# The steps of an attention and expert layer, issued in another order

### What does this kernel compute?

```python
def layer0(x, ctx):                      # 16 heads of width 64, ctx has 64 rows a sequence
    n = x * rsqrt(mean(x * x) + 1e-6) * norm_w
    q, k, v = heads(n @ wq), heads(ctx @ wk), heads(ctx @ wv)
    return x + merge(softmax(q @ k.T) @ v) @ wo

def layer1(x, ctx):                      # 16 heads of width 8
    x = ln1(x + attn(x, x, x, causal=True))
    x = ln2(x + attn(x, ctx, ctx, causal=False))
    p = softmax(x @ router_w + router_b)             # 8 experts
    topw, topi = top_k(p, 2)
    comb = scatter(topi, softmax(topw))
    h = gelu(x @ w1[e] + b1[e])                      # 128 -> 512, for every expert e
    return ln3(x + sum_e comb[:, e] * (h @ w2[e] + b2[e]))
```

### Which lines change?

Before, a table gave each kind of step a time within its part and each group of each part a start; the list was the steps sorted by the sum, so that all groups had the same order within a part. Now the list is written out, one entry for each step, as kind, group and index. Both lists hold the same steps, and the code of no step is touched.

```diff
-TIMES = """
-KK.0@0 KK.1@1742 LR@3316 LN@5687 KV.0@5838 KV.1@6773 LX@7267 LS.0@9060 LS.1@9425 LE.0@9580 LE.1@10053
...
-WS.0@0 WS.1@10 WS.2@20 WS.3@12074 WS.4@17816 WS.5@28929 WS.6@31439 WS.7@42463
+
+STEPS = """
+FW0 KK0 LR0 LN0 KV0 LX0 LR1 KK0.1 KV0.1 KV1 LN1 LS0 LE0 LS0.1 KK2 LE0.1 LP0 LP0.1 KV1.1 WS0 WS0.1 KK2.1 LX1 LT0
+LS1 LT0.1 LV0 LV0.1 LE1 LP1 LR2 SP0 SQ0 SF0 LS1.1 LE1.1 SY0 KV2 KV2.1 LT1 LN2 LX2 LR3 LP1.1 LV1 LN3 SM0 SM0.1
...
+WS0.7 SV2.1 RL0 SE2.3 LS5.1 SV2.2 SV2.3 LE5 RE0 RT0 RG0 RD0 SQ3 SF3 MU0 SO2 MU0.1 RC0 LV4.1 RB0 CM1 LP5 LE5.1
+LP5.1 ST2 MD0 CM1.1 SY3 MU0.2 MD0.1 SM3 CX1 CZ1 SM3.1 MU0.3 SM3.2 KV6 SM3.3 LT5 SM3.4 KV6.1 SM3.5 MD0.2 CE1 SX3
...
+KV7.1 RT1 CV2.1 SZ4 SE4 CP3 LP6.1 MD0.7 SE4.1 CO2 RG1 SV4 RD1 CQ3 SE4.2 LT6.1 RC1 SV4.1 SE4.3 CF3 RB1 CY3 CT2
...
+LT7.1 RT2 CN3 SQ6 SF6 SY6 RG2 MU1.6 CM4 RD2 MU1.7 LV7 MD1.6 CM4.1 MD1.7 RX3 SO5 MU2 RC2 CX4 CZ4 SM6 RB2 SM6.1
...
+CV4.1 MD2.3 CP5 RD3 SE6.1 CO4 LV7.1 SV6 CT4 SE6.2 SV6.1 CQ5 CF5 SE6.3 MU2.4 SV6.2 RC3 MU2.5 SV6.3 CW4 MD2.4 SP7
...
+RD7 MU7 RC7 MN5 MD6.7 RB7 MO5 MN6 MO6 MU7.1 MD7 MU7.2 MD7.1 MU7.3 MD7.2 MU7.4 MD7.3 MU7.5 MD7.4 MU7.6 MD7.5
+MU7.7 MD7.6 MD7.7 MN7 MO7
 """
 
-START = {"L": [3919, 9193, 14316, 20545, 25809, 31642, 36716, 46897],
...
 def pipeline():
-
-    timed = []
-    for entry in TIMES.split():
-        step, time = entry.split("@")
-        kind, _, index = step.partition(".")
-        for g, start in enumerate(START[PART[kind[0]]]):
-            if kind != "KK" or g % 2 == 0:
-                timed.append((start + int(time), len(timed), (kind, g, int(index or 0))))
-    first = [("LR", 0, 0), ("FW", 0, 0)]
-    return first + [step for _, _, step in sorted(timed) if step not in first]
+    out = []
+    for step in STEPS.split():
+        group, _, index = step[2:].partition(".")
+        out.append((step[:2], int(group), int(index or 0)))
+    return out
```

More of the change, by code:

```diff
@@ L63 @@
          "RX": 1, "RL": 1, "RC": 1, "RB": 1, "MD": 1}
-TIMES = """
-KK.0@0 KK.1@1742 LR@3316 LN@5687 KV.0@5838 KV.1@6773 LX@7267 LS.0@9060 LS.1@9425 LE.0@9580 LE.1@10053
[L71 to L79, removed]
-WS.0@0 WS.1@10 WS.2@20 WS.3@12074 WS.4@17816 WS.5@28929 WS.6@31439 WS.7@42463
-"""
-START = {"L": [3919, 9193, 14316, 20545, 25809, 31642, 36716, 46897],
[4 rows of a table removed]
-PART = {"K": "L", "L": "L", "S": "S", "C": "C", "R": "M", "M": "M", "W": "W"}
@@ new lines @@
+LS1 LT0.1 LV0 LV0.1 LE1 LP1 LR2 SP0 SQ0 SF0 LS1.1 LE1.1 SY0 KV2 KV2.1 LT1 LN2 LX2 LR3 LP1.1 LV1 LN3 SM0 SM0.1
+SM0.2 SM0.3 SM0.4 LT1.1 SM0.5 SX0 LX3 LR4 LS2 SZ0 LV1.1 LE2 LS2.1 LN4 SE0 KV3 KV3.1 SE0.1 LP2 SP1 SV0 SE0.2 LX4
+WS0.2 WS0.3 SV0.1 SE0.3 LE2.1 KK4 LR5 SV0.2 LP2.1 LT2 SV0.3 LS3 SQ1 SF1 KK4.1 SO0 LE3 LP3 LT2.1 LS3.1 LN5 ST0
+LV2 SW0 LT3 SY1 LV2.1 SM1 LE3.1 SP2 SM1.1 SM1.2 SM1.3 SM1.4 SM1.5 LV3 SX1 SZ1 SN0 LX5 KV4 KV4.1 LP3.1 CP0 CQ0
+CF0 WS0.4 SE1 SE1.1 LR6 WS0.5 LT3.1 SV1 LN6 SE1.2 SV1.1 SE1.3 CY0 CM0 SV1.2 CM0.1 SV1.3 CX0 WS0.6 SO1 SQ2 SF2
@@ new lines @@
+LS4 LS4.1 LX6 ST1 LE4 KK6 LV3.1 KV5 KK6.1 LP4 SW1 CZ0 CE0 LE4.1 SY2 SM2 KV5.1 SM2.1 CE0.1 SM2.2 CV0 SP3 SM2.3
+SM2.4 CV0.1 SM2.5 CO0 LT4 SX2 LP4.1 CT0 SN1 LV4 CW0 LS5 CP1 SZ2 SE2 CN0 CQ1 CF1 SE2.1 LT4.1 CY1 SV2 RX0 SE2.2
+WS0.7 SV2.1 RL0 SE2.3 LS5.1 SV2.2 SV2.3 LE5 RE0 RT0 RG0 RD0 SQ3 SF3 MU0 SO2 MU0.1 RC0 LV4.1 RB0 CM1 LP5 LE5.1
+LP5.1 ST2 MD0 CM1.1 SY3 MU0.2 MD0.1 SM3 CX1 CZ1 SM3.1 MU0.3 SM3.2 KV6 SM3.3 LT5 SM3.4 KV6.1 SM3.5 MD0.2 CE1 SX3
+SZ3 LT5.1 SW2 LS6 CV1 CE1.1 LV5 CV1.1 SN2 SE3 CO1 LS6.1 LE6 SP4 CT1 SE3.1 SV3 MD0.3 LE6.1 CW1 SE3.2 LV5.1 SV3.1
@@ new lines @@
+CP2 CN1 SE3.3 LP6 CQ2 CF2 CY2 MU0.4 MU0.5 SV3.2 SV3.3 LR7 LN7 SQ4 SF4 SY4 LT6 SO3 MD0.4 SP5 CM2 MU0.6 KV7 CM2.1
+MD0.5 RX1 MU0.7 CX2 RL1 RE1 SM4 LX7 SM4.1 SM4.2 SM4.3 SM4.4 SM4.5 CZ2 ST3 CE2 LV6 SX4 SW3 MD0.6 CV2 SN3 CE2.1
+KV7.1 RT1 CV2.1 SZ4 SE4 CP3 LP6.1 MD0.7 SE4.1 CO2 RG1 SV4 RD1 CQ3 SE4.2 LT6.1 RC1 SV4.1 SE4.3 CF3 RB1 CY3 CT2
+MU1 SV4.2 CW2 SV4.3 LS7 SQ5 SF5 SY5 MU1.1 CN2 CM3 LE7 MD1 SO4 MU1.2 MD1.1 CM3.1 RX2 MU1.3 MD1.2 CX3 CZ3 SM5
+SM5.1 SM5.2 MD1.3 SM5.3 ST4 SM5.4 SM5.5 MU1.4 SW4 MU1.5 SX5 LP7 SN4 CE3 CE3.1 RL2 MD1.4 LS7.1 RE2 CV3 SZ5 CV3.1
@@ new lines @@
+CP4 SE5 LE7.1 CO3 MD1.5 CT3 SE5.1 SV5 LP7.1 MN0 CQ4 SE5.2 LT7 CF4 CY4 SV5.1 SE5.3 CW3 LV6.1 SV5.2 SV5.3 SP6
+LT7.1 RT2 CN3 SQ6 SF6 SY6 RG2 MU1.6 CM4 RD2 MU1.7 LV7 MD1.6 CM4.1 MD1.7 RX3 SO5 MU2 RC2 CX4 CZ4 SM6 RB2 SM6.1
+RL3 MU2.1 RE3 SM6.2 MD2 SM6.3 CE4 SM6.4 ST5 SM6.5 CE4.1 MU2.2 SX6 MD2.1 RT3 CV4 MU2.3 SW5 MD2.2 SN5 RG3 SZ6 SE6
+CV4.1 MD2.3 CP5 RD3 SE6.1 CO4 LV7.1 SV6 CT4 SE6.2 SV6.1 CQ5 CF5 SE6.3 MU2.4 SV6.2 RC3 MU2.5 SV6.3 CW4 MD2.4 SP7
+CY5 SO6 SQ7 MU2.6 SF7 CM5 ST6 MD2.5 CM5.1 SY7 MU2.7 MD2.6 CX5 CZ5 MU3 MD2.7 RB3 MU3.1 CN4 SM7 MD3 RX4 MU3.2
@@ new lines @@
+SM7.1 SW6 CE5 MD3.1 CE5.1 SM7.2 CV5 SM7.3 CV5.1 SN6 MU3.3 CO5 MD3.2 SM7.4 CP6 SM7.5 CQ6 MU3.4 SX7 CF6 MD3.3 CT5
+MU3.5 RL4 RE4 MD3.4 CW5 RT4 SZ7 SE7 CN5 MU3.6 MD3.5 CY6 CM6 MU3.7 SV7 RG4 CM6.1 MD3.6 RX5 SE7.1 MU4 RD4 MD3.7
+RC4 MU4.1 RB4 SE7.2 MD4 RL5 RE5 MU4.2 MO0 MD4.1 SV7.1 MU4.3 CX6 SE7.3 MD4.2 RT5 RG5 SV7.2 RD5 MU4.4 MD4.3 SV7.3
+MN1 MU4.5 SO7 MD4.4 ST7 MU4.6 RC5 SW7 CZ6 CE6 MD4.5 CE6.1 MO1 MU4.7 RB5 MD4.6 CV6 MU5 MN2 CV6.1 SN7 MD4.7 CP7
+CQ7 CF7 CY7 MU5.1 MD5 CO6 MU5.2 MD5.1 MO2 CT6 MU5.3 MD5.2 CW6 MU5.4 CM7 MD5.3 CM7.1 MU5.5 MN3 MD5.4 CX7 CZ7
@@ new lines @@
+MU5.6 CN6 MD5.5 RX6 MU5.7 RL6 MD5.6 RE6 CE7 CE7.1 RT6 RG6 RD6 MU6 MD5.7 RC6 MU6.1 RB6 MO3 CV7 MD6 CV7.1 MU6.2
+CO7 MD6.1 MN4 MO4 CT7 MU6.3 MD6.2 CW7 CN7 MU6.4 MD6.3 MU6.5 MD6.4 RX7 MU6.6 RL7 RE7 MD6.5 RT7 RG7 MU6.7 MD6.6
+RD7 MU7 RC7 MN5 MD6.7 RB7 MO5 MN6 MO6 MU7.1 MD7 MU7.2 MD7.1 MU7.3 MD7.2 MU7.4 MD7.3 MU7.5 MD7.4 MU7.6 MD7.5
+MU7.7 MD7.6 MD7.7 MN7 MO7
+"""
+def pipeline():
+    out = []
[3 more added lines that the diff above has]
+    return out
```

### Where does the old version spend its time?

How to read it: one execution, slowest core, us unless ns; L and a number is a source line. 1 busy time by engine, 2 the same in 40 slices (tenths; PEclk the granted TensorE clock), 3 DMA queues, 4 the chain that set the end, 5 groups by cost and what they waited for, 6 DMA issues and landing times.

```text
span 563.1 us, 11121 instructions
## 1 busy us (share of the span) xinstructions
PE 510.2 (91%) x4336; PEld 425.3 (76%) x4336; DVE 418.7 (74%) x1041; ACT 278.9 (50%) x526; POOL 105.8 (19%) x126
## 2 busy tenths in 40 slices
PE   1988987989897999999998999999999989999895
PEld 1845755557575768997897889789788869989895
DVE  8699989788997878867688687778868676555433
ACT  1324424323551476458538745853873664464542
POOL 5313224220502211113003001300400220000000
PEclk9989999889997999999999999999999999999798
DMA  9930410141141113300430431143042102000000
GB/s 217 283 128 0 99 16 2 30 85 37 37 112 38 39 47 70 72 3 22 104 73 4 101 67 29 33 95 73 4 116 62 21 3 69 15 1 11 1 9 10
DMA packets 65075, 31.55 MB, mean 56 GB/s; under 512 B 15864, under 2 KB 62720, under 8 KB 65024
## 3 DMA queue, kind: packets, MB, share of 16 engines
q1 hardware_dynamic: 60832, 28.75, 21.1%
q10 hardware_dynamic: 4192, 2.10, 1.6%
HBM read 19.30 MB, written 11.53 MB: 55 GB/s over the span
## 4 chain that ended last, share of the span: by engine, by line
PE 59%; DVE 23%; issue 7%; DMA 7%; SPq 3%; ACT 1%; POOL 0%; ACTq 0%; POOLq 0%
PE small L806 31%; PE big L806 23%; PE small L853 3%; DMA ks<-k_d_S 3%; SPq L298 2%; DVE pr L554 2%; DMA pr<-wk_t 2%; DVE l0m L553 2%; DVE w_low L727 1%; PE big L991 1%; DVE l0s L560 1%; DMA k_d_S<-parts_s 1%; PE big L877 1%; DVE w_high L726 1%; DVE oT_s L531 1%
## 5 line engine op out<-in xcount | busy, mean ns | idle before, releaser
L487 ACT ACTIVATE hid<-big,b_sb 128x256 f32<-128x256 f32 x256 | 100.3, 474 | 79.0 <-PE big L806 78.7
L806 PE MATMUL small<-fold_w,hid 128*128 128x128 f32 x1024 | 127.9, 279 | 0.0
L806 PEld LDWEIGHTS small<-fold_w,hid 128*128 128x128 f32 x1024 | 121.0, 194 | 4.1 <-issue 2.4
L712 DVE SCALAR_TENSOR_TENSOR xs<-small,comb,xs 128x128 f32<-128x128 f32 x128 | 39.0, 346 | 56.5 <-PE small L806 56.3
L806 PE MATMUL big<-x_high,w_high 128*128 128x256 f32 x256 | 78.0, 305 | 0.0
L806 PE MATMUL big<-x_high,w_low 128*128 128x256 f32 x256 | 72.2, 282 | 0.0
L806 PE MATMUL big<-x_low,w_high 128*128 128x256 f32 x256 | 72.2, 282 | 0.0
L605 DVE TENSOR_REDUCE negm_s<-big 128x4 f32<-128x1024 f32 (+1 forms) x48 | 56.6, 1217 | 9.8 <-PE big L806 9.5
L463 ACT ACTIVATE pt<-big 128x768 f32<-128x768 f32 x64 | 48.4, 810 | 14.6 <-PE big L806 14.5
L400 POOL TENSOR_SCALAR_AFFINE_SELECT pt<-pt 128x512 f32<-128x512 f32 x64 | 41.3, 648 | 64.7 <-ACT pt L463 62.8
L806 PEld LDWEIGHTS big<-x_high,w_high 128*128 128x128 f32 x256 | 48.7, 190 | 4.1 <-issue 3.3
(11 more groups left out here) (182 smaller groups left out, 878.4 us busy)
## 6 DMA issues: line engine op xcount, KB each, us to landing
qs<-q_d_s SPq DMA_DIRECT2D x8, 384.0 KB, 4.5
ks<-k_d_S SPq DMA_DIRECT2D x16, 192.0 KB, 5.1
qc<-q_d_c SPq DMA_DIRECT2D x8, 384.0 KB, 4.0
hid<-w SPq DMA_DIRECT2D x2, 1024.0 KB, 9.0
q_d_s<-parts_s SPq DMA_DIRECT2D x8, 192.0 KB, 2.1
k_d_S<-parts_s SPq DMA_DIRECT2D x8, 192.0 KB, 2.2
q_d_c<-parts_c SPq DMA_DIRECT2D x8, 192.0 KB, 2.1
q_d_s<-parts_s SPq DMA_DIRECT2D x8, 128.0 KB, 2.1
```

The lines of the kernel that those rows point to most:

```text
L487: ins = nc.scalar.activation(hid[:, i % 2, c, :], big[m % NB][:, c * S:(c + 1) * S], ACT.Gelu, bias=b1_sb[:, i * FC + c:i * FC + c + 1])
L712: ins = nc.vector.scalar_tensor_tensor(xs[:, g * GT + t, :], small[n % NS][:, t * D:(t + 1) * D], comb[:, g * GT + t, e:e + 1], xs[:, g * ...
L806: return nc.tensor.matmul(out_, lhsT, rhs, start=start, stop=stop)
```

### How fast was the old version?

| | before |
|---|---|
| median of 3 runs | 562.1 us (561.23 to 564.28) |
| span of the profiled execution | 563.1 us |
| TensorE busy | 510.2 us (91%) |
| VectorE busy | 418.7 us (74%) |
| ScalarE busy | 278.9 us (50%) |
| GpSimd busy | 105.8 us (19%) |
| matmuls | 4336 |
| moved by DMA | 31.55 MB |

### What did the forecast say?

The prediction took TensorE as the limit for most of the span, with only idle time and clock able to change. Its terms summed as 562.1 - 4 - 2.5 - 2 - 1.5 = 552 us, range 539 to 566.

### What happened to the run time?

New time over old: 1.0707, so slower.

| | before | after |
|---|---|---|
| median of 3 runs | 562.1 us | 602.8 us (602.77 to 603.49) |
| span of the profiled execution | 563.1 us | 601.1 us |
| TensorE busy | 510.2 us | 522.1 us |
| TensorE idle (span less busy) | 52.9 us | 79.0 us |
| VectorE busy | 418.7 us | 426.4 us |

The new list is slower: 1.0707 times the time of before, with a 95% interval of 1.0645 to 1.077. The profiled spans differ by 38.0 us: TensorE is idle for 26.1 us more and busy for 11.9 us more, with the same 4336 matmuls.

What follows compares the result with a forecast made beforehand.

Steps and rivals of the forecast that it cites:

- VectorE has less attention work ahead of the experts: Between 50 and 200 us: about 11.7 us of VectorE score work comes later, so TensorE loses 2.5 us of idle time.
- Several steps now stand ahead of the router's transposition (RC) in groups 1 to 5: Router, groups 1 to 5: steps between RD and RC save 4 of 7.1 us of waits; groups 6 and 7 stay close.
- The splits of w1 are out of the way of the first normalization: Start of the kernel: w1 splits no longer stand ahead of the first normalization, a gain of 2 us.
- 1.5 us of clock come back as experts fill gaps: Between 100 and 200 us: granted clock of 0.94 and 0.93 costs some 6% of 89 us; 1.5 us return.
- The tail keeps its order: End of the kernel, last router and last experts: order unchanged, with no gain or loss in the sum.
- The way to slower that was named: Back-to-back score maxima await VectorE reductions freeing one of three buffers: 1 us per group, eight groups, 570 us; slower 0.24.

### Why was the prediction wrong?

The prediction was 552 us, faster with a chance of 0.61, in a range of 539 to 566 us; the time is 602.8 us.

The main cause of the slowdown is the round trip of queries and keys through DRAM. From their projection to the first score maximum pass about 16 us (15.9 us in a group of the kernel after), and the new list puts less other TensorE work into that time, 10.5 to 14.8 us in the self-attention, than the old one, which had 15.8 us in its later groups and little to spare. TensorE waits 17.7 + 11.7 = 29.4 us for stacked keys, where it waited 7.0 us, and after many of these waits its clock is at half for some us. When the load took what the group before had stored, and no longer depended on the group's own store, the new list took 572.5 us, 30.3 us less, and the old one 556.8 us, only 6.6 us less. So some 24 us of the 40.7 (30.3 - 6.6 = 23.7) come from this dependence, idle time and clock together. And when in the old list only the first maxima were moved up, to about the new list's distance, it took 596.1 us against 563.4 us.

- VectorE has less attention work ahead of the experts, so TensorE loses 2.5 us of idle time between 50 and 200 us: this is the step that failed. It counted the busy time of engines that moved, and not the distance in TensorE's work between a store to DRAM and the matmul that needs it back; the sum has no term for that round trip. The idle time in this stretch rose by 14.5 us, from 19.1 to 33.6. From 200 to 400 us, where the sum saw no loss, it rose by 14.5 us too, from 4.6 to 19.1. The first MD (the second matmul of an expert) did start 2 us earlier than before, at 209.9 us, and that brought no gain in time.
- Several steps now stand ahead of the router's transposition (RC) in groups 1 to 5, so 4 us of the 7.1 us of waits for the router's weights go: right in direction and too small, as 6.6 us went. The list was in part misread. In groups 1 to 4 three steps stood between RD, the router's step ahead of it, and RC before, not little more than one, and in group 4 only one does now. Groups 6 and 7, which were said to keep their spacing, got an expert's second matmul (MD5.7) between RD and RC, and MU6.7 and MD6.6 ahead of RD. Their waits fell from 1.13 to nothing and from 2.00 to 0.49 us, 2.6 us of the 6.6.
- The splits of w1 are out of the way of the first normalization, for 2 us: this much came true, as the first score matmul of layer 0 started at 29.70 us instead of 31.36 us, 1.7 us earlier. But a wait of 3.7 us for a normalized input (xn), which the old list didn't have, came at 59.65 us. TensorE's idle time in the first 50 us went from 15.7 to 16.2 us. And the splits stand elsewhere in VectorE's queue now: for a copy that stands right behind some of them TensorE waits 2.30 us, until 94.82 us.
- 1.5 us of clock come back as experts fill gaps: wrong in sign. The mean clock was 0.83 to 0.90 between 50 and 200 us, where it had been 0.93 to 0.99. With most waits for keys cut out of the new list, TensorE's busy time fell from 522.1 to 506.7 us for the same matmuls, at a mean clock of 0.981 instead of 0.951.
- The tail keeps its order: nearly. The end of the last experts is the same, but two expert steps moved into the last router and its wait for the router's weights is 1.5 us shorter. After 400 us TensorE was idle for 10.0 us of 201, against 13.3 us of 163 in the kernel before.
- The way to slower that was named, score maxima back to back that wait for VectorE to free a buffer, with 570 us: the direction came, the mechanism didn't. A matmul into one of the big buffers waited for the self-attention's reductions (negm_s) for 0.5 us in all, against 1.1 us before; the maxima waited for their keys.

What is left between the two lists when neither load depends on its own group's store, 15.7 us, is idle time for 62.4 - 49.8 = 12.6 us in the profiles. The rows name 8.0 us more for copies out of PSUM that stand behind other steps in VectorE's queue (oT_s, 10.0 against 2.0 us), 6.9 us for the cross-attention's keys in group 0 and 3.7 us for the normalized input, less 6.6 us saved at the router, 12.0 us in all. The 6.9 us are only partly theirs: with group 0's load taken from other parts too that wait was gone, and the kernel took 571.1 us instead of 572.5, as another wait of 4.5 us stood right behind. The wait for oT_s was read from the traces only and not taken away in a run. And it stays open whether another order of the new list's steps keeps the router's gain without these waits; moving the maxima of the new list back by one to five steps doesn't do it (597.9 us): the waits for keys fell from 29.4 to 2.5 us and others, for the maxima themselves above all, took their place.

### What carries over to other kernels?

When a list orders the steps of all engines, read for each long round trip (store, load, first use) how much work of the bounding engine stands between its start and its use, and compare that with the measured latency of the trip. Shares of busy time and the number of steps moved don't show it, and an order that never waits can be less than 2 us away from doing so. A filler step moved to cover one wait is missing behind it: check the next links of the same chain. A wait of TensorE can cost clock as well, so its own length is the least that it costs.

### What did the runs show of the hardware?

Waits of TensorE cost clock too, but not at a fixed price. With most waits for keys cut out of the new list, its idle time fell by 16.6 us and its busy time by 15.4 us, for the same matmuls. With the same cut in the old list with its maxima moved up, idle time fell by 23.6 us and busy time by 5.3 us only. Each is a difference of two single profiles, and the clock also differs between executions of one kernel: the kernel before took 557.4 us at a mean clock of 0.991 and 565.4 us at 0.976.

The drop came late: after 3.48 us without work, matmuls ran at full clock for a us and then at 0.57 on average for four, and after an idle time of 2.65 us in the kernel before, the window from 122 to 126 us had 0.59 as well. A wait of 2.90 us in the kernel after had no drop behind it: the clock was 1.00 from 250 to 300 us.

The way through DRAM has parts of different kinds. In the group of the kernel after, 2.5 + 0.9 us went by while SyncE issued the transfers one after the other, and the last 64 KB of the store took 1.79 us to land. The last of the three loads, 192 KB, took 5.26 us. It shared the DMA engines with the other two, 768 KB in all, and from 111 to 115 us these engines were busy for 0.88 of the time at 146 GB/s, so this part was not mere waiting. The Trainium skill, "DMA: Bandwidth & Descriptors", section "Latency and other measured facts", puts most of a transfer's fixed cost of about 2 us down to the acknowledgement from the memory that it writes. The 1.79 us for 64 KB are no more than that fixed cost, and no run here took the acknowledgement apart from the rest.
